# Attention rounds with four side places, a six-block park layout, and row maxima handed over per four heads

**Trace summary.** One profiled execution on the slowest core, in us unless ns is written; L12 is line 12 of the kernel. 1 busy time (PEld: TensorE's weight loads), 2 busy tenths in 40 slices (PEclk: granted clock), 3 DMA queues, 4 the chain that ended last, 5 costly groups with the idle time before them and its releaser, 6 DMA issues.

```text
span 1344.7 us, 16280 instructions
## 1 busy us (share of the span) xinstructions
PE 1170.6 (87%) x5872; PEld 753.0 (56%) x5872; DVE 820.4 (61%) x1674; ACT 479.6 (36%) x866; POOL 179.1 (13%) x121
## 2 busy tenths in 40 slices
PE   5589898989867899999999998669798989899996
PEld 2243343435436788888888887433343333268885
DVE  3465576575857666665765656466677778545444
ACT  0014454545422322222222222104465757742221
POOL 5411131121013000110110100410000000010000
PEclk9678998989558999999999999757899989999999
DMA  6631323331012332223223121073525253000000
GB/s 217 100 60 31 67 52 64 49 64 37 1 40 65 103 88 97 92 64 98 87 64 102 61 63 34 32 125 61 98 56 96 56 94 113 2 0 17 8 9 31
DMA packets 51601, 87.35 MB, mean 65 GB/s; under 512 B 11169, under 2 KB 20929, under 8 KB 50113
## 3 DMA queue, kind: packets, MB, share of 16 engines
q1 hardware_dynamic: 51520, 86.32, 26.8%
HBM read 68.57 MB, written 17.72 MB: 64 GB/s over the span
## 4 chain that ended last, share of the span: by engine, by line
PE 68%; DVE 15%; DMA 5%; ACT 3%; issue 3%; POOL 3%; SPq 2%; DVEq 0%; POOLq 0%; ACTq 0%
PE bank L1277 23%; PE bank L1286 13%; PE bank L1239 8%; PE bank L1224 8%; PE bank L1164 6%; DVE mx L966 4%; DMA ks<-park 3%; PE bank L1205 3%; SPq L498 2%; PE bank L1189 2%; PE bank L1249 1%; ACT probs L675 1%; PE bank L1268 1%; PE bank L1111 1%; DMA park<-st_lo 1%
## 5 line engine op out<-in xcount | busy, mean ns | idle before, releaser
L966 DVE TENSOR_REDUCE mx<-bank 128x1 f32<-128x307 f32 (+1 forms) x512 | 270.5, 575 | 94.9 <-PE bank L1205 93.0
L675 ACT ACTIVATE probs<-bank 128x512 f32<-128x512 f32 (+1 forms) x448 | 247.9, 593 | 193.6 <-PE bank L1224 191.0
L1205 PE MATMUL bank<-ks,qs 48*128 48x308 f32 (+1 forms) x512 | 203.5, 481 | 50.8 <-DMA ks<-park 29.9
L1224 PE MATMUL bank<-qs,ks 64*128 64x512 f32 (+1 forms) x448 | 189.9, 493 | 18.3 <-ACT probs L675 18.1
L1224 PEld LDWEIGHTS bank<-qs,ks 64*128 64x128 f32 (+1 forms) x448 | 74.5, 186 | 187.5 <-ACT probs L675 132.7
L1277 PE MATMUL bank<-x_th,m_hi 128*128 128x512 f32 x384 | 152.8, 398 | 6.6 <-DVE prod L1031 6.6
L716 ACT ACTIVATE silu<-bank 128x512 f32<-128x512 f32 x96 | 57.4, 598 | 282.6 <-PE bank L1277 282.5
L1277 PE MATMUL bank<-x_th,m_lo 128*128 128x512 f32 x384 | 152.2, 396 | 0.0
L1277 PE MATMUL bank<-x_tl,m_hi 128*128 128x512 f32 x384 | 150.8, 393 | 0.0
L1205 PEld LDWEIGHTS bank<-ks,qs 48*128 48x128 f32 x512 | 92.0, 206 | 96.4 <-DVE mx L966 50.3
L1031 DVE TENSOR_TENSOR prod<-bank,silu 128x512 f32<-128x512 f32 x96 | 66.2, 690 | 123.0 <-PE bank L1277 122.9
(11 more groups left out here) (166 smaller groups left out, 1672.6 us busy)
## 6 DMA issues: line engine op xcount, KB each, us to landing
qs<-park SPq DMA_DIRECT2D x96, 128.0 KB, 4.4
c_wide<-park_c SPq DMA_DIRECT2D x64, 192.0 KB, 2.8
m_raw<-in_moe SPq DMA_DIRECT2D x8, 1152.0 KB, 6.6
c_wide<-park_c SPq DMA_DIRECT2D x64, 128.0 KB, 2.9
park<-st_hi SPq DMA_DIRECT2D x24, 256.0 KB, 2.0
park<-st_lo SPq DMA_DIRECT2D x24, 256.0 KB, 2.3
ks<-park SPq DMA_DIRECT2D x48, 128.0 KB, 7.6
c_wide<-park_c SPq DMA_DIRECT2D x64, 64.0 KB, 2.7
```

What stands on the lines that cost most here:

```text
L675: nc.scalar.activation(probs[0:n, s % P_RING, :], score_b[s % SCORE_N][0:n, :], ACT.Exp, scale=HD ** -0.5).then_inc(L.exp_done, 1)
L966: V.reduce_max(mx[:, par, qt, h:h + 1], max_b[n % MAX_N][:, first:], AX).then_inc(L.max_done, 1)
L1205: mm(max_b[n % MAX_N][:, first:], qs[b % 2][rows, h // 2, qt * P:(qt + 1) * P], ks[b % 2][rows, h // 2, first:], start=True, stop=True).th ...
L1224: mm(score_b[s % SCORE_N][0:n, :], ks[b % 2][rows, h // 2, at:at + n], qs[b % 2][rows, h // 2, :], start=True, stop=True).then_inc(L.score ...
```

**Timings so far.**

- time, median of 3: 1344.91 us (1341.66 to 1345.73)
- profiled execution, its span: 1346.5 us, 1344.7 us
- TensorE busy: 1170.6 us (87%)
- VectorE busy: 820.4 us (61%)
- ScalarE busy: 479.6 us (36%)
- layer 0 attention, about: 0 to 375 us
- experts: 420 to 850 us
- layer 1 attention: 860 to 1150 us

**Reference program.**

```python
x = _layernorm(x + _L0_attn_ref(x, wq, wk, wv, wo, bern_u))      # rotary, 307 of 512 keys, gated value
x = _layernorm(x + _L0_ffn_ref(x, gate_weight, gate_up, down))    # 32 experts of 96, top 8, silu(g)*u
x = _layernorm(x + _L1_attn_ref(x, wq, bq, wk, bk, wv, bv, wo, bo))
x = _layernorm(x + _L1_ffn_ref(x, gate_w, gate_scale, up_w, ...)) # 1024 wide, dequantised

def _L1_attn_ref(x, wq, bq, wk, bk, wv, bv, wo, bo):
    q = (x @ wq.T + bq).reshape(B, S, H, Hd).transpose(0, 2, 1, 3)
    ...
    scores = jnp.einsum('bhqd,bhkd->bhqk', q, k) / jnp.sqrt(jnp.asarray(Hd, x.dtype))
    weights = jax.nn.softmax(scores, axis=-1)
    out = jnp.einsum('bhqk,bhkd->bhqd', weights, v)
```

**Change tried.**

1. A round has four side places instead of three, one after each score and max pair; pv stands between the second and the third pair. Both tables of slots are written anew.
2. Layer 1: `lead` goes from 44 to 24. The row maxima are handed over in four shifts of four heads instead of two of eight. The first stack of the next sequence is issued in round 6 (before: 2) and is first read in round 10 (before: 5). The conversions of the next stage's weights stand in rounds 8 to 15 (before: 6 to 13).
3. The park holds, for queries and keys, all three blocks of a stack. One block is written twice with a broadcast source, so more bytes are written; a stack half is read by 4 transfers of 48 partitions instead of 12 of 16. For this the output columns of the query and key weights are reordered on ScalarE at load, and rope, hmask and bqk are loaded in the same order of partitions by four transfers each.
4. The input loads of layer 0 are cut into several semaphores, so that the first projections wait for fewer of them.

```diff
-    lead = 48 if rope else 44
+    lead = 48 if rope else 24
...
-        plan += maxima(0, 32) + [("shift", 0, 0)] + maxima(32, lead)
+        plan += maxima(0, 16) + [("shift", 0, 0)] + maxima(16, lead)
         slots = [
-            lambda b: ([("chunk", b + 1, 0)], [], []),
-            lambda b: ([("heads", b - 1, 3)], [], [("chunk", b + 1, 1)]),
-            lambda b: ([("out", b - 1, 0), ("stack", b + 1, 0)], [], []),
...
-            lambda b: ([("shift", b, 1)], [], [("norm", b - 1, 1)]),
...
-            lambda b: ([("shift", b + 1, 0)], [], []),
+            lambda b: ([], [], [], [("chunk", b + 1, 0)]),
+            lambda b: ([], [], [], [("heads", b - 1, 3)]),
+            lambda b: ([], [("shift", b, 1)], [], [("out", b - 1, 0)]),
...
+            lambda b: ([], [("shift", b, 2)], [("norm", b - 1, 1)], [("chunk", b + 1, 1), ("stack", b + 1, 0)]),
...
+            lambda b: ([], [("shift", b, 3)], [], [("chunk", b + 1, 3), ("stack", b + 1, 1)]),
...
+            lambda b: ([], [("shift", b + 1, 0)], [], [("xt", b + 2, 0), ("xt", b + 2, 1)]),
...
-            plan += [("score", b, 4 * r)] + units[0:1] + side[0] + [("score", b, 4 * r + 1)] + units[1:2] + side[1]
-            plan += [("score", b, 4 * r + 2)] + units[2:3] + before + [("score", b, 4 * r + 3)] + units[3:4] + side[2] + units[4:]
+            pairs = [[("score", b, 4 * r + i)] + units[i:i + 1] for i in range(4)]
+            plan += pairs[0] + side[0] + pairs[1] + side[1] + before + pairs[2] + side[2] + pairs[3] + units[4:] + side[3]
...
-                        for i, part in enumerate((st_hi, st_lo)):
-                            for to, at, n in cuts:
-                                sp.dma_start(park[b % 2, i, which, half * P:(half + 1) * P, to:to + n],
-                                             part[c % 2][:, at:at + n].bitcast(f32)).then_inc(L.parked[c % 2], 16)
+                        for part, first, end, by in ((st_hi, 0, 2 - which, 2 - which), (st_lo, 1 + which, 1 + which, 1)):
+                            copies = (end - first) // by + 1
+                            for o in range(2):
+                                for to, at, n in cuts:
+                                    rows = part[c % 2][o * P // 2:(o + 1) * P // 2, None, at:at + n].bitcast(f32)
+                                    sp.dma_start(park[b % 2, which, half, o, first:end + 1:by, :, to:to + n].rearrange("s m t -> m s t"),
+                                                 rows.to_broadcast([P // 2, copies, n])).then_inc(L.parked[c % 2], 16)
...
-                            for seg, i in enumerate(order):
-                                heads = park[b % 2, i, which, j * P:(j + 1) * P, :].rearrange("(p o r) t -> o r p t", o=2, r=HD)
-                                for odd in range(2):
-                                    at = 64 * odd + HD * seg
-                                    first = L.col_at[0] if which else 0
-                                    sp.dma_start(stacks[b % 2][at:at + HD, 4 * j:4 * j + 4, first:].bitcast(f32),
-                                                 heads[odd][:, :, first:]).then_inc(L.stacked[j], 16)
+                            for o in range(2):
+                                rows = park[b % 2, which, j, o].rearrange("s (r p) t -> (s r) p t", p=4)
+                                sp.dma_start(stacks[b % 2][64 * o:64 * o + 3 * HD, 4 * j:4 * j + 4, first:].bitcast(f32),
+                                             rows[:, :, first:]).then_inc(L.stacked[j], 16)
...
+            def pair_columns(to, raw, i):
+
+                act_in = raw[:, i].rearrange("q k (c p u) -> q (k c) u p", c=2, p=4)
+                nc.scalar.activation(to[:, i].rearrange("q k (c u p) -> q (k c) u p", c=2, p=4), act_in, ACT.Copy) \
+                    .then_inc(w_paired, 1)
...
-                        pe.wait_ge(L.max_done, 64 * b + 32 * (j + 1))
+                        pe.wait_ge(L.max_done, 64 * b + 4 * L.heads * (j + 1))
```

More of the change, by code:

```diff
@@ L83, in attention_plan @@
         slots = [
[L84 to L95, removed]
+            lambda b: ([], [], [], [("chunk", b + 1, 2)]),
+            lambda b: ([], [("heads", b - 1, 3)], [], [("turn", b + 1, 2)]),
+            lambda b: ([], [("out", b - 1, 0)], [("clamp", b + 1, 2)], [("chunk", b + 1, 3)]),
+            lambda b: ([], [("shift", b, 1)], [], [("turn", b + 1, 3)]),
+            lambda b: ([], [("heads", b, 0)], [("clamp", b + 1, 3), ("stack", b + 1, 1)], [("proj", b - 1, 0)]),
+            lambda b: ([("mend", b - 1, 0)], [("guard", b + 2, 0)], [("guarded", b + 2, 0)], [("proj", b - 1, 1)]),
+            lambda b: ([("pick", b + 1, 0)], [("mend", b - 1, 1)], [("guard", b + 2, 1)], [("gate", b + 1, 0)]),
+            lambda b: ([("guarded", b + 2, 1)], [("heads", b, 1), ("gate_v", b + 1, 0)], [("gate_p", b + 1, 0)], [("chunk", b + 2, 0)]),
+            lambda b: ([("gate_m", b + 1, 0)], [], [("norm", b - 1, 0)], [("turn", b + 2, 0)]),
+            lambda b: ([("norm", b - 1, 1)], [("shift", b + 1, 0)], [("clamp", b + 2, 0)], [("chunk", b + 2, 1)]),
+            lambda b: ([], [("heads", b, 2)], [], [("turn", b + 2, 1)]),
+            lambda b: ([], [("value", b + 1, 0)], [("clamp", b + 2, 1), ("stack", b + 2, 0)], [("value", b + 1, 1)]),
         ]
@@ new lines, in attention_plan @@
+            lambda b: ([], [], [], [("chunk", b + 1, 0)]),
+            lambda b: ([], [], [], [("heads", b - 1, 3)]),
+            lambda b: ([], [("shift", b, 1)], [], [("out", b - 1, 0)]),
+            lambda b: ([], [], [], [("proj", b - 1, 0)]),
+            lambda b: ([], [], [], [("proj", b - 1, 1)]),
+            lambda b: ([], [], [("norm", b - 1, 0)], [("heads", b, 0)]),
+            lambda b: ([], [("shift", b, 2)], [("norm", b - 1, 1)], [("chunk", b + 1, 1), ("stack", b + 1, 0)]),
+            lambda b: ([], [], [], []),
@@ new lines, in attention_plan @@
+            lambda b: ([], [], [], [("chunk", b + 1, 2)]),
+            lambda b: ([], [], [], [("heads", b, 1)]),
+            lambda b: ([], [("shift", b, 3)], [], [("chunk", b + 1, 3), ("stack", b + 1, 1)]),
+            lambda b: ([], [], [], [("value", b + 1, 0)]),
+            lambda b: ([], [], [], [("value", b + 1, 1)]),
+            lambda b: ([], [], [], [("heads", b, 2)]),
+            lambda b: ([], [("shift", b + 1, 0)], [], [("xt", b + 2, 0), ("xt", b + 2, 1)]),
+            lambda b: ([], [], [], []),
@@ L124, in attention_plan @@
         ]
-        ahead = {r: [("convert", r - 6, 0)] for r in range(6, 6 + F_CH)}
+        ahead = {r: [("convert", r - 8, 0)] for r in range(8, 8 + F_CH)}
         ahead[0] = [("fetch", 0, 0)]
@@ L133, in attention_plan @@
             if b == B - 1:
-                side[2] += ahead.get(r, [])
+                side[3] += ahead.get(r, [])
             units = maxima(64 * b + lead + 2 * (32 * r // rounds), 64 * b + lead + 2 * (32 * (r + 1) // rounds))
             before = [("pv", (b * rounds + r - 1) // rounds, (r - 1) % rounds)] if b or r else []
-            plan += [("score", b, 4 * r)] + units[0:1] + side[0] + [("score", b, 4 * r + 1)] + units[1:2] + side[1]
-            plan += [("score", b, 4 * r + 2)] + units[2:3] + before + [("score", b, 4 * r + 3)] + units[3:4] + side[2] + units[4:]
+            pairs = [[("score", b, 4 * r + i)] + units[i:i + 1] for i in range(4)]
+            plan += pairs[0] + side[0] + pairs[1] + side[1] + before + pairs[2] + side[2] + pairs[3] + units[4:] + side[3]
     plan += [("pv", B - 1, rounds - 1)] + after[0] + [("heads", B - 1, 3)] + after[1] + [("out", B - 1, 0)] + after[2]
@@ L230, in build @@
         roped = [place(f"roped{i}", [P, T], f32) for i in range(4)]
+        w1_raw = place("w1_raw", [P, 2, KD, D], f32, at=top[0] - 4 * 4 * T)
         rot = place("rot", [P, 2, T], f32)
@@ L304, in build @@
         assert top[0] <= done_at
-        park = nc.dram_tensor("park", (2, 2, 2, D, T), f32).ap()
-        park_m = nc.dram_tensor("park_m", (2, 2, 8, T), f32).ap()
+        park = nc.dram_tensor("park", (2, 2, 2, 2, 3, P // 2, T), f32).ap()
+        park_m = nc.dram_tensor("park_m", (2, H, T), f32).ap()
         park_c = nc.dram_tensor("park_c", (B, E_N, T), f32).ap()
@@ L327, in layer @@
             L.n, L.rope, L.per_quad, L.rounds = n, r, per_quad, 4 * per_quad
+            L.shifts = 2 if r else 4
+            L.heads = H // L.shifts
             L.plan = attention_plan(per_quad, r)
@@ L352, in layer @@
             L.shift_parked = sem(f"l{n}_shift_parked")
-            L.shifted = [sem(f"l{n}_shifted{i}") for i in range(2)]
+            L.shifted = [sem(f"l{n}_shifted{i}") for i in range(L.shifts)]
             if r:
@@ L365, in build @@
         L0, L1 = layer(0, 3), layer(1, 4)
-        STACK_N = 12
+        STACK_N = 4
         STACK_SET, V_SET = [2, 5], [3, 6]
@@ L373, in parked @@
         def parked(L, c):
-            return L.parked[c % 2], (64 if L.rope and c % 2 else 32) * (c // 2 + 1)
+            return L.parked[c % 2], (128 if L.rope and c % 2 else 64) * (c // 2 + 1)
```

(68 more changed lines are left out.)

23 lines of the change are left out of this document (7 added, 16 removed).

**Forecast.** TensorE was taken to run layer 1 nearly without a break, waiting mostly for stacks. The terms, -13.9 - 4 - 12 + 10 + 4 + 2 - 1, about -15 us, and a few more for the clock gave 1328 us, range 1312 to 1343 us.

**Outcome.** The edit cost 1.8% of the run time.

The changed kernel takes 1364.49 us, median of four runs (1361.47 to 1367.46), against 1343.29 us for the kernel before (four runs, 1325.19 to 1345.73). The ratio is 1.0182, 95% interval 1.0144 to 1.022: slower by about 24 us at 1340 us (the medians differ by 21.2 us), outside the range of the prediction and on the other side. The profiled execution took 1361.47 us, its span 1359.7 us.

What follows compares the result with a forecast made beforehand.

Steps and rivals of the forecast that it cites:

- layer 0 at a gain of 1 us: Layer 0 keeps its lead and work; the 29.9 us of page idle for stacks is nearly all layer 1's; 1 us gained.
- Nearly all of the 13.9 us of stack waits in layer 1: Layer 1, 925 to 1175 us: TensorE's three waits for the next sequence's stack nearly all go, 13.9 us saved.
- Eight fewer read issues: Start of layer 1, last park write to end of the stack's last transfer, 16.1 us: about 4 us saved.
- 20 units fewer before the first score: Layer 1, first reduction to first score: 20 of 44 units, about 0.6 us each, leave; 12 us saved.
- The 20 units were to return: Last sequence's rounds, with TensorE the bound: the 20 units cost 0.48 us each, 10 us added.
- eight more shifts: Layer 1's hand-overs: eight more shifts cost TensorE 0.53 us each, 4 us added.
- 2 us were allowed for new waiting: Layer 1's first score: the first shift has 8 units instead of 12 to get through DRAM; 2 us added.
- A few us more were hoped for from a better clock: Whole kernel: a few us more saved if TensorE's clock holds better without the waits.
- The seven terms: Whole kernel: the sum -13.9 - 4 - 12 + 10 + 4 + 2 - 1, about -15 us.
- The sentence on the other side: Many late layer 1 hand-overs, layer 0's new table colliding with VectorE's chain: together 25 us, 1353 us; slower given 0.07.

**Why the prediction was wrong.**

The forecast was a gain of 15 us; the changed kernel is 1.82% slower, about 24 us. The step that failed worst is the one that put layer 0 at a gain of 1 us: it gave no price to the new park's writes. No one part makes the whole loss: each of three parts, alone on the kernel before, loses.

- **Main cause, the new transfers.** With only the new park layout, its reads and the new loads with the reordered weights, the kernel took 1354.99 us against 1338.23 us, ratio 1.013 (1.0087 to 1.0174), some 17 us. Beside layer 0's new table they cost nearly as much: ratio 1.0141 with both, 1.0036 with the table alone, about 14 us. Layer 1 itself was no longer than before with the transfers alone (329.4 against 332.4 us in the traces), so the loss stands ahead of it. In the traces of the three kernels with the old park layer 1 began at 859.7, 849.1 and 859.6 us; with the new park, in five, at 862.7 to 872.9 us. With the transfers alone, TensorE's waits for the stacks in layer 0 were 17.0 us, where two traces of the old code there had 7.3 and 1.9 us.
- **Second, layer 1's hand-over.** With only the lead of 24, four shifts and the new table of layer 1 the kernel took 1347.71 us, ratio 1.0075 (1.0034 to 1.0117), 10 us slower.
- **Third, layer 0's new table.** Alone it gave 1344.08 us, ratio 1.0036 (1.0014 to 1.0059), 5 us slower: the stack waits went, and the waits for the maxima rose from 7.5 to 16.1 us.

The three sum to 32 us and the whole is 24 us; each has an error of 3 to 6 us, so that the parts hide some of each other is not shown. How the new transfers cost time in the whole kernel stays open. Layer 0's stack waits are 1.2 us there, not 17.0 us, and its waits for the maxima, 16.5 us, are those of the new table alone.

Step by step:

- **Nearly all of the 13.9 us of stack waits in layer 1 were to go, since the stack has four rounds until it is read, not three.** The mechanism was wrong. I counted from the step "stack". The stack can't be sent before the second projection is parked, and that stood in round 1 for a first read in round 5, and stands in round 6 for a read in round 10: four rounds both times. The waits were 20.9 us. The chain from the low part to the landed stack was 16.6 us in the first of them after and 17.4 us before, and that wait hardly changed (6.6 and 7.2 us). The two later ones grew from 3.3 and 3.4 us to 7.4 and 6.9 us: before, the out and proj steps of the preceding sequence, which there is none of at the first wait, stood in rounds 2 to 4, between the stack and its read; they still stand in rounds 2 to 4, but the stack and its read have moved to rounds 6 and 10. So the rounds between are what shrank. With the projection and the stack two rounds earlier no stack wait was left in the rounds, but the scores then waited 31.4 us for the hand-overs, 21.2 us of it in the three that were issued behind a stack, and the kernel took 1374.62 us.
- **Eight fewer read issues were to save 4 us at the start of layer 1.** Mis-sized, and half of the trip was left out. The reads did get quicker, from their first issue to the last landing 12.0 us instead of 13.7 us. But there are twice as many writes, and one takes 0.61 to 0.62 us to issue instead of 0.34 (high part) and 0.43 us (low part). From the ready low part to the landed stack it was 20.3 us instead of 16.5 us, a loss of 3.8 us in place of the gain of 4. The forecast started its clock at the last write's transfer, and so saw nothing of the issues ahead of it; from there it was 15.1 us instead of 16.1 us. In one stack of layer 0 the issues of the reads saved about 3.4 us and those of the writes cost about 3.1 us, and the whole trip took 16.2 us instead of 14.8 us.
- **20 units fewer before the first score were to save 12 us.** Held: the first score came 10.9 us earlier after the first max unit, including the new wait.
- **The 20 units were to return at 0.48 us each, 10 us, and eight more shifts to cost 4 us.** Together oversized. From the first to the last score of layer 1, TensorE was busy 246.8 us instead of 237.3 us, so both together took 9.4 us of busy time, not 14 us; the runs don't part them. In the kernel before, the last rounds had no units and still took 3.1 us each, with TensorE waiting for an exponential in most of them, so some of the returned units may stand in time that was idle; this was not tried.
- **2 us were allowed for new waiting for the row of maxima.** Taken for the first hand-over alone, where it was 0.9 us; the later ones were put at nothing. The waits for the row were 7.4 us in four, and the shift's transposes waited 5.2 us more for maxima only just reduced. Of the 22.1 us by which the scores took longer, 12.6 us were idle time of TensorE: 7.0 us more for the stacks, 6.5 us for the row and 5.2 us for the shifts, less some 6 us by which other waits, most of all for exponentials and transposed heads, got shorter. With 8 more units of lead and each shift one round earlier both new waits went, layer 1 took 331.4 instead of 344.4 us, and the time was 1353.21 us, ratio 1.0121 (1.0067 to 1.0175). So the missing slack is some 8 us (by the ratios) to 11 us (by the medians) of the loss.
- **Layer 0 was to gain 1 us.** Wrong, and the largest miss in the total. The forecast put nearly all of the page's 29.9 us of stack waits in layer 1; 22.6 us are there and 7.3 us in layer 0. Layer 0's lead is the same, but its stacks go through the same park, and its table was rewritten. With the hand-over put back and these two left, the kernel was still 1.41% above before.
- **A few us more were hoped for from a better clock.** The seven terms give 1330 us from 1344.91; the forecast of 1328 us took 2 us for this. The granted clock fell, from 0.95 to 0.91 in the rounds of layer 1 and from 0.911 to 0.904 over the whole trace.

The sentence on the other side named late hand-overs and VectorE's chain in layer 0, with 25 us. That its sum is so near to the 24 us measured is luck: it left out the largest part, the transfers, and four of the sixteen hand-overs were waited for, not many. I gave it 0.07, as I had looked up only where layer 1 waits.

Which piece of the transfers makes them late stays open: the writes cut in two halves of 64 partitions, the 48-partition reads, or the block written twice (25.27 MB written to HBM instead of 17.72 MB). Kernels that would part them were not run. The share of the new loads and of the reordering on ScalarE was not run either; the first max unit of layer 0 came 1.5 us later.

**What to carry to other kernels.**

Count the slack of a prefetch from the instruction that makes its data, not from where its transfer stands in the list, and count it in microseconds of the rounds between, since moving side work shortens them. Fewer reads gain nothing if the writes ahead of them are cut finer and lose more: add up the whole trip, from the first write's issue to the last read's landing. A lead that is shortened to start earlier must leave room for one full trip of each hand-over, and a small urgent transfer must not be issued behind a large one.

**What the runs showed of the hardware.**

- A write of 64 partitions took SyncE 0.61 us to issue where its source was broadcast to two copies (high part) and 0.62 us where it was written once (low part), in the median; plain writes of 128 partitions took 0.34 and 0.43 us. The second copy is not what makes the issue longer.
- Four reads of 48 partitions had all landed 9.5 us after the first issue, twelve of 16 partitions with the same bytes 11.1 us after it (one stack of layer 0).
- A round trip of one small hand-over through DRAM took 4.9 us with no stack ahead of it; issued 0.9 us behind the last reads of a stack of 1.5 MB, it reached its score after 11.3 us.
- Two traces of the same code for layer 0, that of the kernel before and that with only layer 1's hand-over changed, had layer 1 begin at 859.7 and 849.1 us. From the first to the last score of layer 0 TensorE was busy 259.7 of 289.6 us at a granted clock of 0.86 in the first, and 255.1 of 279.3 us at 0.88 in the second. A single trace of this stage is uncertain by some 10 us; differences there need medians.
